# Weight loads by order of need, two other loads later, and new places for the side work in a routed-expert kernel

## The diff under test

- W1 of the first two slots is asked for ahead of the first W2 by use. The other W2 by use are issued one by one in the loop of the slots, each with a semaphore of its own; a slot waits for its own.
- The broadcast of the output biases (1 MB) moves from the parameters to behind the second W2 by use and has a semaphore of its own. The parameters so count 24 loads. The fill of the empty rows moves to the fourth pass of the loop.
- `wide` waits for the projection of the last layer, with a drain, in the later two chunks.
- TensorE does eight matmuls of 128x128 (`in_motion`) whose product is not used, ahead of the first slot.
- Nearly all numbers in the tables of places are new. `log_sigmoid` moves from place 96 (the third slot, ahead of its `activate`) to 312 (the seventh, behind it).

```diff
--- before.py
+++ after.py
@@ -20,49 +20,49 @@
 SUB = 24
...
-GATES = [[4248, 5304, 7056, 8640], [4824, 5832, 7896, 9481], [5376, 6432, 9144, 10200]]
...
-PROJECT = [[4584, 5568, 7440, 9216], [5137, 6096, 8641, 9792], [5760, 7248, 9408, 10560]]
...
-R_RANKS = [[None, None, 192, 744], [6288, 8064, 9864, 11280]]
-R_PLACE = [[None, None, 48, 192], [1608, 2064, 2473, 2808]]
...
+GATES = [[4248, 5328, 7056, 8640], [4800, 5832, 8256, 9481], [5208, 6720, 9120, 10176]]
...
+PROJECT = [[4560, 5664, 7392, 9192], [5088, 6144, 8544, 9744], [5713, 6960, 9408, 10488]]
...
+R_RANKS = [[None, None, 192, 552], [6240, 7944, 9816, 11280]]
+R_PLACE = [[None, None, 48, 144], [1560, 2017, 2472, 2808]]
...
     2760]]]
 R_SCATTER = [[[None, None, None, None], [None, None, None, None], [72, 120, 168, 216], [264, 312, 360, 408]],
...
-LAYER_COLUMNS = 74
-EXP_LOG_A = 96
-LOG_SIGMOID = 96
...
+LAYER_COLUMNS = 96
+EXP_LOG_A = 120
+LOG_SIGMOID = 312
@@ -293,8 +293,10 @@
         s_par = sem("params_loaded")
         s_rt = sem("router_weights_loaded")
         s_rb = sem("router_bias_loaded")
+        s_b2 = sem("output_bias_loaded")
         s_x = [sems("x_loaded", NT // TPC), sems("x_mid_loaded", NT // TPC)]
         s_w = sem("second_weights_loaded")
+        s_wl = sems("second_weights_by_use", LATER)
         s_order = sem("order_of_second_weights")
         s_c1 = sem("pool_consts")
         s_c2 = sem("consts_ready")
@@ -366,7 +368,7 @@
         r_rb = sems("inverse_turned", HC)
         r_xx = sems("layer_input", HC)
 
-        N_PAR = 25
+        N_PAR = 24
 
         block = ctx.enter_context(nc.Block())
 
@@ -415,8 +417,6 @@
                         load(vec_rows[pos:pos + NL, b * DO:(b + 1) * DO], src)
                 for b in range(NB):
                     load(lay_l[b * DO:(b + 1) * DO, :, 0:4], conv_w.rearrange("l c k -> c l k"))
-                load(b2_all[:, :], b2_in.rearrange("e d -> (e d)")[None, :].to_broadcast([P, E * D]))
-
 
                 sp.wait_ge(s_zero, 1)
                 nat = rec[:, 0:RAW_D].rearrange("p (m l i) -> p m l i", m=3, l=NL)
@@ -449,7 +449,7 @@
             def second_weights_by_use(k):
                 eb = sp.value_load(later[0:1, k:k + 1], min_val=EAGER * FC, max_val=(E - 1) * FC)
                 sp.dma_start(w2[:, ds(eb * (WE // FC), WE)].rearrange("p (c d) -> p c d", c=FC),
-                             w2_rows[ds(eb * (F // FC), F), :].rearrange("(c p) d -> p c d", p=P)).then_inc(s_w, 16)
+                             w2_rows[ds(eb * (F // FC), F), :].rearrange("(c p) d -> p c d", p=P)).then_inc(s_wl[k], 16)
 
             def slot_rows(p, i):
                 row = sp.value_load(tab_row[p][0:1, i:i + 1], min_val=0, max_val=E * REGION - P)
@@ -501,6 +501,10 @@
 
                         with has_tile(sp, used if i + W1S >= FIXED[0] else None, 0, i + RING - 3):
                             next_rows(0, i + RING - 1)
+                    if i + 2 < LATER:
+                        second_weights_by_use(i + 2)
+                    if i == LATER - 1:
+                        empty_rows(0)
                     if i == FIRST[0][1]:
                         empty_rows(1)
                     if i in WITH:
@@ -558,17 +562,15 @@
             load_parameters()
 
             sp.wait_ge(s_tab, 1)
-            slot_weights(0, 0)
+            for i in range(2):
+                slot_weights(0, i)
             sp.wait_ge(s_order, 1)
             second_weights_by_use(0)
             for i in range(RING - 1):
                 next_rows(0, i)
-            for i in range(1, W1S):
-                slot_weights(0, i)
-                second_weights_by_use(i)
-            for k in range(W1S, LATER):
-                second_weights_by_use(k)
-            empty_rows(0)
+            second_weights_by_use(1)
+            sp.dma_start(b2_all[:, :], b2_in.rearrange("e d -> (e d)")[None, :].to_broadcast([P, E * D])).then_inc(s_b2, 16)
+            slot_weights(0, 2)
 
             first_pass()
             between_passes()
@@ -746,6 +748,10 @@
             def wide(c):
 
                 dve.wait_ge(s_pow[LN], c + 1)
+                if c >= HC:
+
+                    dve.wait_ge(r_y[c % 2], turn(NL - 1, c - HC))
+                    dve.drain()
                 rs = inv_std[1][c % 2][:, 0:NJ].rearrange("p (b j) -> p j b", b=NB)
                 v.tensor_copy(r_a_b[c % 2].rearrange("p (j b n) -> p j b n", b=NB, n=DO),
                               rs[:, :, :, None].to_broadcast([P, TPC, NB, DO])).then_inc(r_si[c % 2], 1)
@@ -1157,6 +1163,8 @@
 
             def finish(p, i):
                 eb = expert_of(dve, p, i)
+                if (p, i) == (0, 0):
+                    dve.wait_ge(s_b2, 16)
                 dve.wait_ge(m_y[p], i + 1)
                 v.tensor_tensor(y_b[:, :], b_out[i % 2], b2_all[:, ds(eb * (D // FC), D)], ALU.add)
                 dve.drain()
@@ -1635,6 +1643,11 @@
                                 counts(f, c)
 
 
+            def in_motion(n):
+
+                for _ in range(n):
+                    t.matmul(b_hid[1][:, 0:P], ident[:, :], ident[:, :], start=True, stop=True)
+
             def turn_input(p, i):
                 pe.wait_ge(m_xn[p], i + 1)
                 if i:
@@ -1676,7 +1689,9 @@
             def second_expert(p, i):
                 if p == 0 and i < LATER:
 
-                    pe.wait_ge(s_w, 16 * (EAGER + i + 1))
+                    if i == 0:
+                        pe.wait_ge(s_w, 16 * EAGER)
+                    pe.wait_ge(s_wl[i], 16)
                 return expert_of(pe, p, i)
 
             def second_products(p, i):
@@ -1785,6 +1800,7 @@
             turn_logits(0, 3)
             pe.wait_ge(s_tpe, 2)
             pe.wait_ge(s_tab, 1)
+            in_motion(8)
             turn_input(0, 0)
             first_pass()
             last_pass()
```

More of the change, by code:

```diff
@@ L39 @@
[L39 to L42, removed]
-PROJECT = [[4584, 5568, 7440, 9216], [5137, 6096, 8641, 9792], [5760, 7248, 9408, 10560]]
-SQUARES = [[1128, 1370, 1923, 2281], [1273, 1512, 2164, 2448], [1441, 1920, 2353, 2641]]
@@ L52 @@
-R_PLACE = [[None, None, 48, 192], [1608, 2064, 2473, 2808]]
[L53 to L56, removed]
+LN_POW = [984, 1272, 1705, 2089]
+LN_WIDE = [1008, 1297, 1728, 2114]
+LN_LOGITS = [4081, 5160, 6865, 8472]
+LN_KEEP_LOGITS = [1033, 1276, 1708, 2136]
@@ new lines @@
+DOWN = [4080, 5162, 6864, 8473]
+KEEP_DOWN = [1032, 1278, 1707, 2160]
+LN_MOMENTS = [[984, 985], [1272, 1273], [1680, 1681], [2064, 2066]]
+LN_TRANSPOSE = [[3984, 4032], [5089, 5113], [6672, 6721], [8304, 8424]]
+LN_KEEP = [[984, 1008], [1273, 1275], [1657, 1705], [2088, 2112]]
+UP = [[5760, 5856], [7057, 7104], [9480, 9504], [10584, 10944]]
+ADD = [[1443, 1465], [1776, 1800], [2376, 2378], [2689, 2737]]
+SPREAD = [[4104, 5163, 6912, 8496], [4656, 5736, 7872, 9312], [5161, 6384, 8641, 9888]]
+RESCALE = [[1032, 1299, 1731, 2118], [1153, 1440, 2016, 2328], [1296, 1633, 2208, 2473]]
@@ new lines @@
+TAP = [[1034, 1320, 1752, 2162], [1176, 1440, 2016, 2330], [1277, 1656, 2208, 2472]]
+CONVOLVE = [[1033, 1300, 1752, 2136], [1176, 1442, 2040, 2352], [1298, 1657, 2256, 2497]]
+GATES = [[4248, 5328, 7056, 8640], [4800, 5832, 8256, 9481], [5208, 6720, 9120, 10176]]
+TANH = [[1080, 1322, 1755, 2164], [1200, 1464, 2064, 2377], [1321, 1704, 2280, 2544]]
+GATE_INPUT = [[1080, 1344, 1778, 2209], [1224, 1488, 2112, 2379], [1320, 1704, 2304, 2569]]
+ROOT = [[1104, 1368, 1920, 2256], [1224, 1488, 2137, 2378], [1392, 1706, 2329, 2592]]
@@ new lines @@
+SCAN = [[1104, 1392, 1824, 2280], [1248, 1512, 2116, 2401], [1416, 1730, 2329, 2593]]
+PROJECT = [[4560, 5664, 7392, 9192], [5088, 6144, 8544, 9744], [5713, 6960, 9408, 10488]]
+SQUARES = [[1128, 1416, 1921, 2304], [1272, 1536, 2161, 2424], [1418, 1753, 2352, 2640]]
+NORMS = [[4608, 5712, 7440, 9264], [5112, 6192, 8592, 9792], [5737, 7008, 9456, 10560]]
+RMS_ROOT = [[1152, 1417, 1922, 2328], [1274, 1560, 2163, 2448], [1419, 1754, 2376, 2641]]
+INVERSE = [[1152, 1417, 1968, 2305], [1274, 1585, 2160, 2448], [1441, 1753, 2353, 2688]]
@@ new lines @@
+R_POW = [[None, None, 0, 73], [1512, 1848, 2424, 2760]]
+R_CHOOSE = [[None, None, 1, 97], [1536, 1969, 2424, 2784]]
+R_EXP = [[None, None, 48, 121], [1561, 1992, 2449, 2808]]
+R_RANKS = [[None, None, 192, 552], [6240, 7944, 9816, 11280]]
+R_PLACE = [[None, None, 48, 144], [1560, 2017, 2472, 2808]]
+R_COUNTS = [[None, None, 288, 696], [6312, 8160, 9960, 11352]]
+R_KEEP_COUNTS = [[None, None, 73, 168], [1584, 2065, 2474, 2832]]
+R_TURN_LOGITS = [5952, 7368, 9576, 11040]
+R_MOMENTS = [[[None, None], [None, None], [None, None], [0, 72]], [[1464, 1489], [1777, 1825], [2377, 2400], [2736,
@@ L64 @@
-EXP_LOG_A = 96
-LOG_SIGMOID = 96
+    [[1560, 1608, 1656, 1704], [2040, 2088, 2136, 2160], [2472, 2520, 2568, 2616], [2808, 2856, 2904, 2952]]]
+TABLE_PARTS = [[[None, None, None, None, None, None], [169, 216, 240, 264, 288, None]], [[1586, 1587, 1632, 1634,
+    1656, 1729], [2067, 2113, 2115, 2117, 2119, 2281], [2496, 2520, 2544, 2568, 2592, 2616], [2833, 2856, 2857,
```

(4 more changed lines are left out.)

## The computation

```python
def moe(x):                      # x [4096, 256], 8 experts, top 1, the same weights both times
    probs = softmax(x @ Wr + br)
    gate, idx = max(probs), argmax(probs)
    xn = ln(x) * ln_g + ln_b
    hid = relu(xn @ W1[idx] + b1[idx])        # W1 [8, 256, 1024]
    return (hid @ W2[idx] + b2[idx]) * gate   # W2 [8, 1024, 256]

def recurrence(x):               # 2 sequences of 2048
    s = x @ down_w.T             # 256 -> 64
    for l in range(3):
        c = causal_conv(s, 4 taps) + conv_b[l]
        r, i = sigmoid(c @ Wr[l].T + ..), sigmoid(c @ Wi[l].T + ..)
        a = exp(8 * r * log_sigmoid(log_a[l]))
        hs = scan(a * h + sqrt(1 - a*a) * i * c)
        s = rms_norm(hs @ ow[l].T) * norm_w[l]
    return s @ up_w.T            # 64 -> 256

x = x + 0.5 * moe(ln(x))
x = x + recurrence(ln(x))
x = x + 0.5 * moe(ln(x))
```

## Baseline

| what | us |
|---|---|
| median of three | 753.76 |
| lowest, highest | 752.64, 755.38 |
| the profiled execution | 748.28 |
| its span | 746.5 |
| TensorE busy | 677.3 (91%) |
| VectorE busy | 408.1 (55%) |
| ScalarE busy | 272.5 (37%) |
| GpSimd busy | 171.4 (23%) |

### Profiler output for the unedited kernel

The page is one execution under the profiler, slowest core; times in us unless marked ns, Lnnn a source line. Parts: engine busy times, 40 slices in busy tenths (PEclk is TensorE's granted clock), DMA queues, the critical chain, the costliest instruction groups (busy, mean ns, idle before and its releaser), DMA issues.

```text
span 746.5 us, 15486 instructions
## 1 busy us (share of the span) xinstructions
PE 677.3 (91%) x4398; PEld 588.3 (79%) x4398; DVE 408.1 (55%) x1427; ACT 272.5 (37%) x642; POOL 171.4 (23%) x178
## 2 busy tenths in 40 slices
PE   5669899799999999999997969999889989999993
PEld 4348798799988888898766838888679889999992
DVE  7456475233345578787768754785657533333331
ACT  3223131222235468655344534743323223223230
POOL 4632334111121120123412330122313411111111
PEclk8557899999999999999998977999999999999998
DMA  9969762765663454426362154343164564553530
GB/s 292 318 191 359 241 182 90 268 197 203 201 210 135 143 198 135 142 80 225 98 223 69 74 191 138 132 135 107 44 248 162 192 220 143 180 170 133 167 129 13
DMA packets 59920, 126.51 MB, mean 169 GB/s; under 512 B 8106, under 2 KB 36661, under 8 KB 59701
## 3 DMA queue, kind: packets, MB, share of 16 engines
q1 hardware_dynamic: 53204, 108.50, 44.4%
q0 software_dynamic: 6624, 16.92, 6.3%
HBM read 106.36 MB, written 20.35 MB: 170 GB/s over the span
## 4 chain that ended last, share of the span: by engine, by line
PE 71%; DVE 8%; issue 7%; DVEq 4%; DMA 3%; SPq 3%; POOL 2%; another core or an unknown queue 1%; ACT 0%; POOLq 0%; ACTq 0%
PE bank L1671 31%; PE bank L1657 30%; PE bank L1644 2%; DMA pay<-routed_rows 2%; PE bank L1570 2%; POOL routed_rows L623 2%; PE bank L1577 1%; PE bank L1508 1%; PE bank L1582 1%; PE bank L1603 1%; DVEq L395 1%; DMA routed_rows<-rows,dest 1%; DVE st L733 1%; PE bank L1560 1%
## 5 line engine op out<-in xcount | busy, mean ns | idle before, releaser
L1657 PE MATMUL bank<-mn_t,w 128*128 128x128 f32 x2368 | 290.1, 280 | 3.3 <-DVE act_t L1154 3.3
L1671 PE MATMUL bank<-w,act_t 128*128 x1184 | 284.6, 392 | 7.1 <-DVE res L1167 4.3
L1657 PEld LDWEIGHTS bank<-mn_t,w 128*128 128x128 f32 x2368 | 280.0, 196 | 13.5 <-issue 9.6
L1671 PEld LDWEIGHTS bank<-w,act_t 128*128 128x128 f32 x1184 | 224.6, 196 | 44.1 <-issue 15.6
L1154 DVE TENSOR_SCALAR act_t<-bank,vec 128x128 f32<-128x128 f32 x296 | 83.4, 344 | 122.0 <-PE bank L1657 108.1
L1389 ACT ACTIVATE mn_t<-bank,vec 128x128 f32<-128x128 f32 x152 | 61.4, 455 | 229.5 <-PE bank L1644 208.2
L1399 ACT ACTIVATE act_t<-bank,vec 128x128 f32<-128x128 f32 x296 | 84.9, 369 | 80.0 <-PE bank L1657 79.6
L1161 DVE TENSOR_TENSOR y_b<-bank,b_all 128x256 f32<-128x256 f32 x74 | 31.4, 424 | 112.3 <-PE bank L1671 96.9
L632 POOL DMA_INDIRECT out_x<-res,pay x37 | 37.7, 1018 | 213.7 <-DVE res L1167 165.2
L632 POOL DMA_INDIRECT x_middle<-res,pay x37 | 37.2, 1005 | 215.6 <-DVE res L1167 170.1
L623 POOL DMA_INDIRECT routed_rows<-rows,dest x64 | 63.2, 987 | 62.1 <-PE bank L1657 22.7
(11 more groups left out here) (211 smaller groups left out, 456.0 us busy)
## 6 DMA issues: line engine op xcount, KB each, us to landing
w<-in_L_ffn_W SPq DMA_DIRECT2D x82, 1024.0 KB
pay<-routed_rows SPq DMA_DIRECT2D x78, 130.0 KB, 2.1
rows<-in_L_attn_h SPq DMA_DIRECT2D x8, 512.0 KB, 5.5
rows<-x_middle SPq DMA_DIRECT2D x8, 512.0 KB, 4.6
routed_rows<-fill SPq DMA_DIRECT2D x2, 1040.0 KB
routed_rows<-rows,dest POOLq DMA_INDIRECT x64
b_all<-in_L_ffn_b SPq DMA_DIRECT2D x1, 1024.0 KB
x_middle<-res,pay POOLq DMA_INDIRECT x37
```

What stands on the lines that cost most here:

```text
L1657: last = t.matmul(b_hid[half][:, c % 4 * P:(c % 4 + 1) * P], w1[i % W1S][:, k * F + c * P:k * F + (c + 1) * P], mn_t[p][i % 2][:, k * P:(k ...
L1671: last = t.matmul(b_out[i % 2], act_t[i % 2][:, c * P:(c + 1) * P], w2[:, ds(eb * (WE // FC) + c * D, D)], start=c == 0, stop=c == FC - 1)
```

## A guess before measuring

TensorE was taken to bound the kernel from 60 us on. Gains of 5 us (third slot), 0.6 (loads, biases) and 0.5 (recurrence places), with added matmuls a draw, made 753.8 less 6, or 747.8 us, range 741 to 755.

## Timing with the edit

Faster: a run takes 3.0% less time than it did.

The kernel after the change takes 731.23 us in the median (730.1 to 732.01), against 753.76 us before (752.64 to 755.38). The ratio is 0.9698, with a 95% interval from 0.9676 to 0.972. The profiled execution took 730.1 us, with a span of 728.4 us. The forecast was 747.8 us, 741 to 755. Medians in this text are over all executions of a kernel, and the ratios leave out those that were over 1.5% slower than its fastest.

A forecast was written before the change was run, and what follows sets the result against it.

The forecast's parts named there:

- the new places counted as 0.5 us: Recurrence: new places could take part of the 7.7 us its gates wait for the convolution; 0.5 us gain, several either way.
- The early pause: Third slot: moving the log-sigmoid chain ends TensorE's 2.85 us wait and slow products behind it; 5.9 us, 5 taken.
- TensorE hardly waits for a load here: Weight loads and biases: reason given why loads in order of need and later biases save only about 0.6 us.
- the 0.6 us forecast for the loads alone: Weight loads in order of need and later biases: a saving of about 0.6 us.
- The eight added matmuls as a draw: Ahead of the first slot: 2.8 us cost against at most 2.5 us back from an earlier risen clock; counted as even.
- The slower side: New places make waits elsewhere, each with a slow clock behind; two give about 760 us; chance 0.13 for slower by over 0.3%.

## Looking back

### Why the prediction was wrong

- **The main cause.** The gain comes from the new places of the recurrence and the second routing. They end 10.3 us of TensorE's idle time in slots 34 to 49 (counted from 1 by their starts) and give back 8.0 us of slow products: the granted clock goes from 0.88 to 0.95 in the first eight of these slots and from 0.96 to 0.99 in the rest. These slots are 18.3 us shorter, of the 18.1 us between the two profiled spans. With all new numbers and nothing else of the change but one wait that they need, the kernel took 734.3 us against 754.0 us, 19.7 of the 22.5 us. With the rest of the change and the new numbers only from place 1722 to 2358 it took 735.4 us, and with them only from place 2358 on 740.8 us, against 749.8 us with all numbers old. In the traces the first shortens slots 34 to 41 from 114.4 to 100.9 us, and the second slots 42 to 49 from 86.2 to 81.5 us.
- **The step that failed: the new places counted as 0.5 us.** The prediction saw the 7.7 us for which TensorE's gates wait for the convolution (5.53 and 2.21 us), called the outcome of so many numbers open, and took 0.5 us, with no working behind the number. This term measured 19.7 us with the old order of loads and 18.6 us with the new one. The stretch held more than these two waits: TensorE stood for 20.7 us in these 16 slots, and it was slow behind the waits. The windows of the trace before would have shown both, 98.1 us busy in 112.0 us at a clock of 0.88. The prediction charged a slow clock to the pause of 2.85 us in the third slot, and did not do so for the one of 5.53 us.
- **The early pause goes, but for another reason.** For the pause of 2.85 us that it put in the third slot (counted by starts of slots it lies in the fourth) the prediction took 5.9 us (the pause and the slow products behind it) and put it down to the chain of the log-sigmoid. With only the chain and the first routing moved, the kernel took 754.7 us against 754.0 us, and TensorE waited for 6.95 us at nearly the same point. With the loads reordered and the chain at its old place, the pause was gone. VectorE had waited 4.85 us for a small load of rows, and so came late to the chain. That load was asked for 14.2 us after the start of the first slot, behind the weights and the fill, and took 9.28 us; with the loads reordered it was asked for after 8.9 us. In that place the start of a slot to the start of the next took 13.4 us before and 7.4 us after, so the size of 5.9 us was right, and its cause was not: the chain is at most a part of the pause.
- **"TensorE hardly waits for a load here" was wrong** for that reason. It waited for VectorE, and VectorE for the load. The loads and the rest, with old places, took 749.8 us (ratio 0.9928, 0.9879 to 0.9977), which is 4 to 5 us (with an interval from 2 to 9) and not the 0.6 us forecast for the loads alone. The forecast had the pause in another term; the sum of the two, 5.6 us, is near what this kernel gained, which is luck in part, since the cause was another.
- **The eight added matmuls as a draw: right in the sum, not in its parts.** The prediction set 2.8 us of cost against at most 2.5 us given back. They take 3.56 us, but TensorE waits 3.07 us more for its first input behind them, so they cost nothing. What they give back doesn't show: the first slot's 32 products take 5.93 us after the change and 6.38 before, but over the kernels tried they take 5.3 to 6.2 us with the added matmuls and 5.4 to 6.4 without.
- **The later start of the first slot** (62.5 us, 56.0 us before) was not foreseen, and isn't the change's. A kernel with the same instructions up to there as before starts it at 60.6 us. Every profile but that of the kernel before has a wait of 10.3 to 13.6 us on VectorE in the routing ahead of it. The profiled execution of the kernel before took 748.3 us, 5.5 us under its median. That is why the traces lie 18.1 us apart and the medians 22.5 us.
- **The slower side** named new waits with a slow clock behind each, at about 760 us. The new numbers didn't make them, but a mixture of new and old ones did: with new places for the first two chunks and old ones for the last two, the kernel took 763.7 us, and one wait alone was 6.33 us.

### What to carry to other kernels

Where side work is laid between the products of a busy TensorE, take the windows of each stretch first: idle time plus the loss at a low clock is the most that better places can bring, and one wait in a list shows only a part. A pause that a chain of small operations seems to make can come from a load that lands late ahead of the chain. Places of several engines belong together: part of a good table on top of an old one can be slower than either (763.7 us, against 731.2 and 753.8). Test a table by a cut in time and not by kind of work.

### What the hardware showed beside this

VectorE has long waits for which the profile names no engine of this core. One of 4.52 us ends at 436.27 us in the trace before, just ahead of TensorE's wait of 5.53 us, and one of 4.29 us at 520.95 us, ahead of the one of 2.21 us:

```profile
436.27 0.69 DVE L1085 TENSOR_TENSOR seq<-rec,bank 128x512 f32<-128x512 f32 x1 [4.52 <-remote]
...
520.95 1.13 DVE L1154 TENSOR_SCALAR act_t<-bank,vec 128x128 f32<-128x128 f32 x4 [4.29 <-remote]
```

By the code, the first instruction waits for transposes of TensorE and for ScalarE, whose records end at 431.79 and 434.03 us, and the second for first products of TensorE alone, whose record ends at 517.09 us. The trace has the signal of those transposes at 436.25 us. So VectorE goes on 3.9 to 4.5 us behind the recorded end of TensorE's work. The ends of TensorE's records are modelled. These waits go with the order of the instructions. The first is there with old places (4.57 us) and with only the first routing's new (4.52 us), and gone with the places from 1722 new. The second stays in that kernel (4.12 us) and is down to 1.07 us with the places from 2358 new. That kernel also has the first, at 3.03 us with one of 2.29 us behind it. In the eight profiles, TensorE's wait at the gates behind the first one (5.53 us before the change) is 5.4 to 5.6 us in the four that have the first wait, and 2.6 to 2.9 us in the four that don't. So part of what the new places bring may be that these waits fall away. Why the results come late stays open, since no run took one away by itself.

A third such wait holds VectorE in the routing at the start. It ends at 42.14 us after the change and lasts 12.05 us:

```profile
42.14 0.17 DVE L844 COPY cnt<-bank 128x8 f32<-128x8 f32 x1 [12.05 <-remote]
```

By the code it waits for the counts that TensorE makes in a matmul whose record ends at 30.27 us, 11.9 us earlier, and TensorE itself stands for 10.42 us until 40.70 us. The wait is there in the profiles of all kernels but the one before, at 10.3 to 13.6 us, also where nothing ahead of it was changed. It fits the later start of the first slot in all of them.

The granted clock of the records and the durations don't always agree. From 20 to 50 us the record says 1.00 after the change and 0.50 before, and eight matmuls of the logits take 1.93 us in both. After the change:

```profile
40.70 1.93 PE L1531 MATMUL bank<-xn_t,wr_c 128*32 128x512 f32 x8 [10.42 <-issue]
...
425.21 1.06 PE L1531 MATMUL bank<-xn_t,wr_c 128*32 128x512 f32 x8
```

At 425 us they take 1.06 us. Behind a wait of 10.42 us the duration is the surer sign. Nor does the mean granted clock of an execution tell its time: after the change one took 731.01 us at 0.941 and another 732.01 us at 0.979.
